# The residual base of a token group, made by ScalarE from PSUM with scale plus one instead of by an addition on VectorE

**Profile.** How to read it: one execution, slowest core, us unless ns; L and a number is a source line. 1 busy time by engine, 2 the same in 40 slices (tenths; PEclk the granted TensorE clock), 3 DMA queues, 4 the chain that set the end, 5 groups by cost and what they waited for, 6 DMA issues and landing times.

```text
span 3150.6 us, 50356 instructions
## 1 busy us (share of the span) xinstructions
PE 2783.5 (88%) x14544; PEld 2148.4 (68%) x14544; DVE 2606.5 (83%) x8212; ACT 1638.7 (52%) x3241; POOL 1830.3 (58%) x1908
## 2 busy tenths in 40 slices
PE   6799788999999999999999999974999999999944
PEld 4466466666666766676676666664788888888844
DVE  5467499999999999999999999977788888875655
ACT  2244355555555655555555555555555555542234
POOL 0000177777667777777777777734677777775400
PEclk9899999999999999999999999986999999999987
DMA  6566499999999999999999999964777777777699
GB/s 195 167 198 178 124 410 402 391 410 409 409 405 405 403 403 402 408 402 400 406 403 404 403 405 403 402 258 150 234 236 241 247 240 232 243 229 226 212 354 378
DMA packets 355856, 1010.27 MB, mean 321 GB/s; under 512 B 57004, under 2 KB 79276, under 8 KB 355468
## 3 DMA queue, kind: packets, MB, share of 16 engines
q0 software_dynamic: 215808, 759.59, 61.2%
q1 hardware_dynamic: 139788, 247.66, 25.6%
HBM read 859.65 MB, written 147.42 MB: 320 GB/s over the span
## 4 chain that ended last, share of the span: by engine, by line
DMA 32%; PE 28%; DVE 18%; POOL 7%; issue 7%; ACT 5%; SPq 1%; POOLq 0%; ACTq 0%; DVEq 0%
DMA patch<-patch_table,index 28%; DVE banks L883 9%; PE banks L1340 7%; PE banks L1352 7%; PE banks L1210 6%; DVE blend L883 5%; POOL patch L536 4%; DMA out_y<-res 3%; ACT banks L635 2%; PE banks L1329 2%; POOL results L554 2%; PE banks L1311 2%; PE banks L1293 1%; POOL patch_table L546 1%; ACT zsh L589 1%
## 5 line engine op out<-in xcount | busy, mean ns | idle before, releaser
L536 POOL DMA_INDIRECT patch<-patch_table,index x1296 | 1227.1, 947 | 856.0 <-DVE bnmv L895 381.7
L1268 PE MATMUL banks<-samp,wdcn 128*128 128x256 f32 x5184 | 1227.6, 380 | 0.0
L883 DVE SCALAR_TENSOR_TENSOR banks<-patch,weight,banks 128x256 f32<-128x256 f32 x2592 | 1114.8, 482 | 82.4 <-ACT banks L635 44.1
L1268 PEld LDWEIGHTS banks<-samp,wdcn 128*128 128x128 f32 x5184 | 935.7, 190 | 100.7
L635 ACT ACTIVATE banks<-patch,weight 128x256 f32<-128x256 f32 x1296 | 618.3, 478 | 677.6 <-DMA patch<-patch_table,index 493.5
L1255 PE MATMUL banks<-ident,blend 128*128 128x128 f32 x2592 | 479.6, 294 | 132.7 <-DVE blend L883 103.5
L1255 PEld LDWEIGHTS banks<-ident,blend 128*128 128x128 f32 x2592 | 262.9, 141 | 439.9 <-issue 345.4
L883 DVE SCALAR_TENSOR_TENSOR blend<-patch,weight,banks 128x256 f32<-128x256 f32 x1296 | 560.4, 473 | 0.0
L554 POOL DMA_INDIRECT results<-yrow,dest_i x320 | 326.0, 1019 | 157.9 <-issue 85.0
L642 ACT ACTIVATE samp<-banks 128x512 f32<-128x512 f32 x648 | 375.4, 579 | 39.8 <-PE banks L1268 39.4
L546 POOL DMA_INDIRECT patch_table<-tok,to_row x288 | 277.0, 962 | 158.1 <-issue 84.7
(11 more groups left out here) (164 smaller groups left out, 2394.1 us busy)
## 6 DMA issues: line engine op xcount, KB each, us to landing
xrow<-patch_table SPq DMA_DIRECT2D x160, 258.0 KB
ygot<-results SPq DMA_DIRECT2D x72, 512.0 KB, 7.2
w2b<-in_experts SPq DMA_DIRECT2D x80, 384.0 KB, 3.8
patch_table<-xn SPq DMA_DIRECT2D x48, 576.0 KB, 3.4
patch<-patch_table,index POOLq DMA_INDIRECT x1296, 9.0
w1s<-in_experts SPq DMA_DIRECT2D x80, 256.0 KB
xin<-in_x SPq DMA_DIRECT2D x48, 384.0 KB, 4.1
xx<-in_x SPq DMA_DIRECT2D x36, 512.0 KB, 5.9
```

What stands on the lines that cost most here:

```text
L536: pool.indirect_dma_start(patch[:, n % SLOTS, :], None, table[0:ENTRIES], bass.IndirectOffsetOnAxis(ap=index[:, tile, k:k + 1], axis=0),). ...
L883: ins = nc.vector.scalar_tensor_tensor(blend[:, t % 2, j] if c == CORNERS - 1 else acc, patch[:, n % SLOTS, c * C:(c + 1) * C], weight[:, ...
L1268: last = nc.tensor.matmul(cv_ps[g % 2][:, m], wdcn[:, h, k, m * P:(m + 1) * P], samp[:, t % 2, h], start=(k == 0 and h == 0 and m == 0), s ...
```

**Timings so far.**

| | before |
|---|---|
| median of 3 runs | 3152.26 us (3148.8 to 3153.34) |
| profiled execution, its own time | 3152.37 us |
| profiled execution, span | 3150.6 us |
| granted TensorE clock, mean over the span | 0.968 |

**Computes.**

```python
x = x + conv_ref(ln_c(x), ...)            # deformable conv, batch norm, relu
t = to_tokens(x)                          # N = 18432 tokens of 256
n = (t - mean(t)) / sqrt(var(t) + 1e-5)   # ln_t, per token
out = n
for e in range(8):                        # combine: two gates per token, 0 for the others
    h = gelu(n @ w1[e] + b1[e])
    out = out + combine[:, e:e + 1] * (h @ w2[e] + b2[e])
t = t + out                               # so the base is t + n
x = from_tokens(t)
```

**Modification.** The base `t + n` is written as `t * (r + 1) + bias`, where `r` is one over the deviation of the token and `bias` is minus mean times `r`. VectorE makes `r + 1` for the group (a 128x4 operation) when it makes `r` and the bias, and ScalarE makes the base from `t1_ps` with four activations of 128x256, in the first quarter of the following step, ahead of that quarter's GELU. The 128x1024 addition on VectorE goes; of the function it stood in, the small copy of the token numbers stays, now with a wait of its own for the scatters that last read that buffer.

```diff
@@ -209,6 +209,7 @@
         tst = sb("tst", [P, MT, 6], F32, sm)
         tmv = sb("tmv", [P, MT, 2], F32, sm)
         tr = sb("tr", [P, MT], F32, sm)
+        tr_plus_1 = sb("tr_plus_1", [P, MT], F32, sm)
         tbias = sb("tbias", [P, MT], F32, sm)
         tstd = sb("tstd", [P, MT], F32, sm)
         lmax = sb("lmax", [P, MT, 1], F32, sm)
@@ -702,6 +703,13 @@
                                                     bias=tbias[:, t:t + 1], scale=tr[:, t:t + 1])
                     last.then_inc(tok_done, 1)
 
+                def residual(g):
+                    act.wait_ge(tscale_done, g + 1)
+                    for t in range(MT):
+                        last = nc.scalar.activation(base[:, g * MT + t], t1_ps[:, t], ACT.Identity,
+                                                    bias=tbias[:, t:t + 1], scale=tr_plus_1[:, t:t + 1])
+                    last.then_inc(base_done, 1)
+
                 def gelu(m):
                     act.wait_ge(h_done, m + 1)
                     if m >= 2:
@@ -720,6 +728,8 @@
                             token_deviation(s)
                         if q == 3 and s < MGROUPS:
                             tokens(s)
+                        if q == 0 and 1 <= s <= MGROUPS:
+                            residual(s - 1)
                         if 0 <= n + 1 < HALF_BLOCKS:
                             gelu(n + 1)
                         if q == 0 and 1 <= s <= MGROUPS:
@@ -955,12 +965,14 @@
                     dve.wait_ge(tstd_done, g + 1)
                     nc.vector.reciprocal(tr[:], tstd[:]).then_inc(dve_recip, 1)
                     dve.wait_ge(dve_recip, g + 1)
+                    if g > 0:
+                        dve.wait_ge(base_done, g)
+                    nc.vector.tensor_scalar(tr_plus_1[:], tr[:], 1.0, None, ALU.add)
                     nc.vector.scalar_tensor_tensor(tbias[:], tmv[:, :, 0], -1.0, tr[:], ALU.mult, ALU.mult).then_inc(tscale_done, 1)
 
-                def residual(g):
-                    dve.wait_ge(tok_done, g + 1)
-                    nc.vector.tensor_tensor(base[:, g * MT:(g + 1) * MT, :], t1_ps, tok[:, g % TOKBUF, :, 0:C],
-                                            ALU.add).then_inc(base_done, 1)
+                def token_numbers(g):
+                    if g >= TOKBUF:
+                        dve.wait_ge(scattered[g % TOKBUF], g // TOKBUF * (16 * TOP * MT))
                     nc.vector.tensor_copy(tok[:, g % TOKBUF, :, C], token_at[:, g * MT:(g + 1) * MT])
 
                 def center_logits(g):
@@ -1130,7 +1142,7 @@
                         gating = 1 <= s <= MGROUPS
                         entering = s < MGROUPS
                         if q == 0 and gating:
-                            residual(s - 1)
+                            token_numbers(s - 1)
                         if q == 0 and entering and s >= FIRST:
                             add_x(s)
                         if q == 0 and placing:
```

**Forecast.** It took small-operation chains to bound the first eight steps, and nearly full TensorE with full GpSimd the mixed stretch. 3152 - 4 (first stretch) - 4 (mixed stretch) = 3144 us, range 3131 to 3151 us.

**After the run.** Change in run time: -0.52%.

The changed kernel takes 3135.78 us (median of 4 runs, 3133.64 to 3136.99) against 3152.8 us of the kernel before in the same runs: 17.0 us less by the medians, a ratio of 0.9948 with a 95% interval of 0.9936 to 0.996. The profiled execution of the changed kernel took 3136.99 us with a span of 3134.8 us, 15.8 us under the span before.

The account below looks back on a forecast made before the run.

Parts of the forecast that it names:

- The stretch in which tokens enter alone: First eight steps, no expert block at work: shorter wait ahead of the token transposes, seven repetitions, about 4 us gained.
- its four activations more per group: ScalarE, about half idle, base wanted only after the token transposes: activations like the 1.94 us token pass, counted as nothing.
- the mixed stretch: About 2,224 to 2,820 us, blocks and tokens together: 13.3 us of late transposes could go, 4 us kept as gain.
- a GpSimd that does not bind: Alternative for the mixed stretch: GpSimd does not limit after all, and the kernel ends near 3134 us.
- the 9.3 us that I took off for GpSimd: Mixed stretch: part of the 13.3 us not counted, as scatters fall behind and VectorE waits for their output buffers.
- The way to a slower kernel: Earlier x addition stretches scatters 0.5 us in 28 steps, first-stretch gain lost: near 3162 us; chance of slower 0.06.

**Why the direction was right and the size too small.**

**Main cause, shown.** In the kernel before, VectorE made the residual base with an addition of 1.21 us that stood ahead of its read of the token ranks. TensorE may overwrite the PSUM bank (a part of the memory that it writes to) of these ranks only after the read, so its token transposes started 0.49 us late in each of 27 steps, 13.3 us in all, in a stretch of 596 us in which TensorE waited only 15.0 us otherwise. With the base made by ScalarE this wait is zero, the 27 steps fell from 565.2 to 550.9 us, and the kernel from 3152.8 to 3135.78 us. With the addition kept on VectorE and only moved behind the rank read, the kernel took 3139.99 us against 3153.24: most of the gain is the place in the queue, not the engine. What the other 4 us come from was not separated.

**The stretch in which tokens enter alone: right.** I forecast 4 us from the shorter chain; the distance from the first to the seventh step's transposes fell by 3.4 us. The wait ahead of the transposes fell from 1.17 to 0.40 us in each step, of which I had put 0.7 down to the addition.

**ScalarE: right.** I counted nothing for its four activations more per group (1.95 us). They run where it was waiting: in the mixed stretch its wait for the token transposes fell from 91.3 to 53.6 us. And the base is ready before TensorE wants its bank: the transposes of the next group show no wait there.

**The mixed stretch: the step that failed.** I kept only 4 of the 13.3 us, on the argument that GpSimd is full as well, because its scatters and issue gaps filled 597.5 us of a 596 us window. The measured gain there is 14.3 us, and the kernel came out near the 3134 us that I had named for a GpSimd that does not bind. The busy time was not all work: 16 scatters of 0.96 us with an issue gap of 0.305 us each (68.3 us over 224 gaps) are 20.24 us of the 20.91 us step, and nearly all of the rest, 0.65 us, was one result scatter that lasted 1.61 instead of 0.96 us. In the timeline of the kernel before:

```profile
2511.18 0.96 POOL L546 DMA_INDIRECT patch_table<-tok,to_row  x1 [0.30 <-issue]
...
2512.01 1.22 DVE L942 TENSOR_TENSOR base<-base,xx 128x1024 f32<-128x1024 f32 x1
...
2512.45 1.61 POOL L554 DMA_INDIRECT results<-yrow,dest_i  x1 [0.30 <-issue]
```

Its start lay 0.44 us into VectorE's addition of x, and it ended 0.83 us after that addition, in nearly every step: GpSimd, the faster loop, ran ahead until it hit the addition and was held there. That is a wait which the profile books as busy time; I had seen the stretched scatter, but left its excess in the sum. With a fill added to GpSimd that costs its queue 0.18 us per step, the kernel before kept its time (3154.0 against 3153.24 us) and the stretched scatter shrank to 1.43 us. So 0.18 us of the 0.65 us are shown to be slack by this run; that all of it is, is read from the trace of the changed kernel, where the step fell by 0.63 us and the stretch was nearly gone. 27 times 0.65 us is 17.6 us, enough for the whole gain; the 9.3 us that I took off for GpSimd were mis-sized because I counted some 18 us of waiting as work.

**The way to a slower kernel** that I named, an earlier addition of x that stretches a scatter by 0.5 us more per step, did not come: in the usual step of the changed kernel one scatter starts 0.2 us ahead of the addition and takes 0.96 us, and the next starts 1.05 us into it and takes 1.00 us.

**What of the argument was right.** The limit exists, only further down. The changed kernel's usual step is 20.28 us, just above GpSimd's 20.24 us; VectorE's waits for result scatters rose from 12.6 to 64.4 us; and the same fill costs the changed kernel 14 us (3149.99 against 3135.78). With the addition only moved behind the rank read, steps of about 20.1 us alternate with some of 21 us and more, and the mean is 20.5; that the scatters set this mean fits, but was not tested. By these figures a further cut of TensorE's work in this stretch would be mostly lost to the scatters, which was not tested either.

**TensorE's wait ahead of the first expert layer** also fell, from 0.54 to about 0.38 us per step, which I had not counted. In one quarter of a step, the small operation on the rows behind VectorE's row copy took 0.22 instead of 0.37 us, which would account for it. This was seen in the traces and not tested alone.

**What to carry to other kernels.**

What an operation costs can lie in the next one of its queue and in who waits for that: look for the read that frees a bank or a buffer, and put nothing ahead of it that can come later. Before an engine is called full, compare its repeated instruction at its usual length with the long ones; if the long ones end at a fixed distance from another engine's instruction, their excess may be waiting, and a small dummy operation on that engine shows whether there is slack. After such a gain the next limit may be close: here the usual new step of 20.28 us is 0.04 us above GpSimd's 20.24 us.

**What the runs showed of the hardware.**

A GpSimd scatter whose start falls inside VectorE's 1.22 us addition of x (both inputs in SBUF) ends about 0.83 us after the addition does: it lasts 1.61 us when it starts 0.44 us into it, 1.43 us at 0.62, 1.96 us at 0.09. One that had started 0.2 us ahead of the addition keeps its 0.96 us. The residual addition that was removed, with one input in PSUM, did not stretch any: in the kernel before, all 28 scatters that start beside it in the mixed stretch, most of them 0.37 us into it, took 0.96 us. The Trainium skill, page "SBUF — State Buffer", section "Who interferes with whom", says that a VectorE instruction with two SBUF inputs contends with a GpSimd instruction that reads SBUF, and that one with at most one SBUF input, outside the modes that use both ports, does not. If a scatter is taken as an instruction that reads SBUF, as its row offsets lie there, the trace agrees in both respects, with the 1.61 us and the 0.96 us just named.

A fill of a 128x256 tile on GpSimd lasts 0.33 us, but delays the next scatter by only 0.18 us: it starts as the scatter before it ends, and the gap behind it is 0.16 us, where 0.30 us otherwise follow a scatter.
